# Building the sparse products of layer 0: late units split in two halves, another engine for clearing, stores in pieces, and one wide mask matmul

### Which function is being tuned?

```python
msgs = edge_weight[:, None] * x[dst]
agg = segment_sum(msgs, src, num_segments=6250)
x1 = layernorm(x + agg @ W0.T)
# layer 1 (a GCN with degrees of dst), layer 2 (weighted, with an MLP), layer 3 (GCN, layernorm), each
# as x = layernorm(x + layer(x))
```

### Which lines change?

- The units after the last weighted window are `halved`: 25 of a unit's 49 blocks go to PSUM bank 6 and are added by VectorE from PSUM, the other 24 go to bank 7, are copied by ScalarE as bf16 into one of two buffers, and are added by VectorE one unit later.
- Windows are cleared by one VectorE instruction over 128 x 6272 (times zero, in place) instead of four ScalarE instructions, and only where a later window uses the buffer. The first window keeps its ScalarE instructions. They are due one step earlier than the last ones of before.
- What passed 255 is no longer counted in each window: after the stage VectorE takes the maximum of the degrees `degB` from node 64 on, and five small instructions check the window bounds.
- Each store of a window to `Ad` or `Awd` is issued as seven DMAs of 896 columns.
- The mask `lowerb`, which was multiplied once for each of four 128-column slices, is multiplied once with a broadcast right side of 512 columns.

Left out below are the renamed waits that follow from these.

```diff
@@ -33,6 +33,9 @@
 ZL = 24
 ZM = 25
 LOADREGS = 14
+PIECES = 7
+PIECE = LAST // PIECES
+LEAST = 64
 TRING = 8
 SUMS = 8
...
@@ -101,16 +104,18 @@
 FIRST = {w: next(u for u in UNITS if u.w == w) for w in range(NWIN)}
 FINAL = {w: [u for u in UNITS if u.w == w][-1] for w in range(NWIN)}
 TURN = {w: i for i, w in enumerate(ORDER)}
+FIRSTHALF = 25
 for u in UNITS:
-    u.copied = TURN[u.w] > LASTHOT and u.at % 2 == 1
+    u.halved = TURN[u.w] > LASTHOT
+HALVED = [u for u in UNITS if u.halved]
+for i, u in enumerate(HALVED):
+    u.half = i
+turns = [(u, 0) for u in UNITS if not u.halved]
+for i, u in enumerate(HALVED):
+    turns += [(u, 0)] + [(HALVED[i - 1], 1)] * (i > 0)
+turns.append((HALVED[-1], 1))
 for u in UNITS:
-    u.copies = sum(q.copied for q in UNITS[:u.at])
-for u in UNITS:
-    u.turn = u.at
-    if u.copied and u.at + 1 < NU:
-        u.turn = u.at + 1
-    if u.at and UNITS[u.at - 1].copied:
-        u.turn = u.at - 1
+    u.turns = [turns.index((u, h)) for h in range(2) if (u, h) in turns]
 def lowest(g):
...
@@ -132,7 +137,12 @@
     return max((p for p in range(NWIN) if TURN[p] < TURN[w] and buffer_of(p) == buffer_of(w)), key=TURN.get, default=None)
-def cleared_at(w, i):
+def cleared_at(w, i=3):
+
+    return FINAL[w].step + 3 + (i // 2 if w == 0 else 0)
+
+
+def weights_cleared_at(w, i):
     return FINAL[w].step + 3 + i // 2
...
@@ -1092,11 +1102,15 @@
             if w < HWIN:
                 sp.wait_ge(s_aew, FINAL[w].hots + 1)
-                sp.dma_start(Awd[w, :, :], Aww).then_inc(s_aww, 16)
-            sp.wait_ge(s_ae, max(u.turn for u in UNITS if u.w == w) + 1)
+                for b in range(PIECES):
+                    part = slice(PIECE * b, PIECE * b + PIECE)
+                    sp.dma_start(Awd[w, :, part], Aww[:, part]).then_inc(s_aww, 16)
+            sp.wait_ge(s_ae, max(max(u.turns) for u in UNITS if u.w == w) + 1)
             if TURN[w] >= 2:
-                sp.wait_ge(s_aw[TURN[w] % 2], 16 * (TURN[w] // 2))
-            sp.dma_start(Ad[w, :, :], Aw[buffer_of(w)]).then_inc(s_aw[TURN[w] % 2], 16)
+                sp.wait_ge(s_aw[TURN[w] % 2], 16 * PIECES * (TURN[w] // 2))
+            for b in range(PIECES):
+                part = slice(PIECE * b, PIECE * b + PIECE)
+                sp.dma_start(Ad[w, :, part], Aw[buffer_of(w)][:, part]).then_inc(s_aw[TURN[w] % 2], 16)
         def transfers(p):
...
@@ -1116,12 +1130,13 @@
         def source_rows(i):
             if i >= 1:
                 pe.wait_ge(s_eq, i)
+            pe.matmul(PS[0].rearrange("p (j e) -> p j e", j=CG), lowerb[:, :], identb.unsqueeze(1).broadcast_to([128, CG, 128]),
+                      start=True, stop=False)
             for j in range(CG):
                 c = CG * (G0 + i) + j
                 o = PS[0][:, 128 * j:128 * j + 128]
-                pe.matmul(o, lowerb[:, :], identb[:, :], start=True, stop=False)
                 pe.matmul(o, srch[:, c:c + 1].broadcast_to([128, 128]), identb[:, :], start=False, stop=False)
-                last = pe.matmul(o, srcl[:, c:c + 1].broadcast_to([128, 128]), identb[:, :], start=False, stop=True)
+                last = pe.matmul(o, srcl[:, c:c + 1].broadcast_to([128, 128]), identb[:, :], start=False, stop=j == CG - 1)
             last.then_inc(s_sr, 1)
         def equals(i):
...
@@ -1277,12 +1294,22 @@
         def build_unit(u):
-            if u.at:
-                before = UNITS[u.at - 1]
-                if before.copied:
-                    s_ca.of(pe, ("unit", before.at))
-                else:
-                    pe.wait_ge(s_ae, before.turn + 1)
+            before = UNITS[u.at - 1] if u.at else None
+            if before:
+                pe.wait_ge(s_ae, before.turns[0] + 1)
+            if u.halved:
+                for half, (a, b) in enumerate(((0, FIRSTHALF), (FIRSTHALF, NT))):
+                    if half and before.halved:
+                        s_ca.of(pe, ("unit", before.at))
+                    if half:
+                        pe.wait_ge(s_aew, NUW)
+                    for i in range(u.k):
+                        p = u.place + i
+                        pe.wait_ge(s_ah, p + 1)
+                        last = pe.matmul(PS[6 + half][:, 0:(b - a) * u.n], ohs[:, p // CG % 3, :, p % CG],
+                                         ohk[:, p % OHRING, a * u.n:b * u.n], start=i == 0, stop=i == u.k - 1)
+                    last.then_inc(s_amw if half else s_am, 1)
+                return
             width = NT * u.n
             for i in range(u.k):
                 p = u.place + i
...
@@ -1306,14 +1333,14 @@
         def unit_copy(u):
-            if u.copied:
-                sc.wait_ge(s_am, u.at + 1)
-                for q in UNITS[:u.at]:
-                    if q.copied and q.copies == u.copies - 1:
-                        sc.wait_ge(s_ae, q.turn + 1)
-                s_ca.mark(("unit", u.at), sc.activation(ABW[:, 0:NT * u.n], AB[:, 0:NT * u.n], ACT.Identity))
-
-        def unit_out(u):
+            if u.halved:
+                sc.wait_ge(s_amw, NUW + u.half + 1)
+                if u.half >= 2:
+                    sc.wait_ge(s_ae, HALVED[u.half - 2].turns[1] + 1)
+                n = (NT - FIRSTHALF) * u.n
+                s_ca.mark(("unit", u.at), sc.activation(ABW[u.half % 2][:, 0:n], PS[7][:, 0:n], ACT.Identity))
+
+        def unit_out(u, half=0):
             q = u.at - FIRST[u.w].at
             if q % 8 == 0:
...
@@ -1326,20 +1353,25 @@
                 for s in s_zero:
                     s.by(v)
             else:
-                v.wait_ge(s_ae, u.turn)
-            if u.at - FIRST[u.w].at < 2 and user_before(u.w) is not None:
-                v.wait_ge(s_az, TURN[user_before(u.w)] + 1)
+                v.wait_ge(s_ae, u.turns[half])
+            if u.at - FIRST[u.w].at < 2 and user_before(u.w) == 0:
+                v.wait_ge(s_az, 1)
+            if u.at - FIRST[u.w].at < 2 and user_before(u.w):
+                s_xs.of(v, ("clear", user_before(u.w)))
             if u.at - FIRST[u.w].at < 2 and TURN[u.w] == LASTHOT + 2:
                 v.wait_ge(s_azw, HWIN)
-            if u.copied:
+            if half:
                 s_ca.of(v, ("unit", u.at))
-                got = ABW[:, 0:NT * u.n]
+                got = ABW[u.half % 2][:, 0:(NT - FIRSTHALF) * u.n]
             else:
                 v.wait_ge(s_am, u.at + 1)
-                got = AB[:, 0:NT * u.n]
+                got = AB[:, 0:(FIRSTHALF if u.halved else NT) * u.n]
             aw = slots(Aw[buffer_of(u.w)])
+            if u.halved:
+                aw = aw[:, FIRSTHALF:NT, :] if half else aw[:, 0:FIRSTHALF, :]
             v.tensor_tensor(aw, got.rearrange("p (b s) -> p b s", s=u.n), aw, ALU.add).then_inc(s_ae, 1)
-            spread.evicted.add(u.at)
+            if half or not u.halved:
+                spread.evicted.add(u.at)
             if u.hot:
                 if u.hots:
                     v.wait_ge(s_aew, u.hots)
...
@@ -1349,19 +1381,26 @@
                 aw = slots(Aww)
                 v.tensor_tensor(aw, PS[7][:, 0:NT * u.n].rearrange("p (b s) -> p b s", s=u.n), aw, ALU.add).then_inc(s_aew, 1)
-        def window_clear(w, i):
-
-            if w < HWIN and i in (0, 2):
-                sc.wait_ge(s_aww, 16 * (w + 1))
-                for b in (i, i + 1):
-                    done = sc.activation(Aww[:, 1568 * b:1568 * b + 1568], nought[:, 0:1].broadcast_to([128, 1568]), ACT.Identity)
-                if i == 2:
-                    done.then_inc(s_azw, 1)
-            sc.wait_ge(s_aw[TURN[w] % 2], 16 * (TURN[w] // 2 + 1))
-            part = Aw[buffer_of(w)][:, 1568 * i:1568 * i + 1568]
-            done = sc.activation(part, part, ACT.Relu, bias=neg255[:, 0:1], accum_out=full[:, 4 * w + i:4 * w + i + 1])
+        def weights_clear(w, i):
+
+            sc.wait_ge(s_aww, 16 * PIECES * (w + 1))
+            for b in (i, i + 1):
+                done = sc.activation(Aww[:, 1568 * b:1568 * b + 1568], nought[:, 0:1].broadcast_to([128, 1568]), ACT.Identity)
+            if i == 2:
+                done.then_inc(s_azw, 1)
+
+        def first_clear(i):
+
+            sc.wait_ge(s_aw[0], 16 * PIECES)
+            part = Aw[buffer_of(0)][:, 1568 * i:1568 * i + 1568]
+            done = sc.activation(part, part, ACT.Relu, bias=neg255[:, 0:1], accum_out=full[:, i:i + 1])
             if i == 3:
                 done.then_inc(s_az, 1)
+
+        def window_clear(w):
+
+            v.wait_ge(s_aw[TURN[w] % 2], 16 * PIECES * (TURN[w] // 2 + 1))
+            s_xs.mark(("clear", w), v.tensor_scalar(Aw[buffer_of(w)], Aw[buffer_of(w)], 0.0, None, ALU.mult))
         def dense_turn(t):
...
@@ -1494,22 +1532,25 @@
             link(v.tensor_scalar(ctl[0:1, 5:6], ctl[0:1, 5:6], 7, None, ALU.logical_shift_right))
             link(v.tensor_scalar(ctl[0:1, 5:6], ctl[0:1, 5:6], float(NG), 1.0, ALU.mult, ALU.add))
-        spread.evicted, spread.offs, spread.owed = set(), {}, []
+        spread.evicted, spread.offs = set(), {}
         def additions(us):
```

(48 more changed lines are left out.)

### What does the profiler show before the change?

One profiled execution on the slowest core, in us unless ns is written; L12 is line 12 of the kernel. 1 busy time (PEld: TensorE's weight loads), 2 busy tenths in 40 slices (PEclk: granted clock), 3 DMA queues, 4 the chain that ended last, 5 costly groups with the idle time before them and its releaser, 6 DMA issues.

```text
span 3720.8 us, 58479 instructions
## 1 busy us (share of the span) xinstructions
PE 2860.9 (77%) x18926; PEld 2095.1 (56%) x18926; DVE 1915.0 (51%) x6625; ACT 1262.0 (34%) x3464; POOL 2466.3 (66%) x2275
## 2 busy tenths in 40 slices
PE   3989878778887737799957895779876664799974
PEld 2767656556666626554436773356665553455553
DVE  6888777666667528422243334423354445122278
ACT  3565676667777716400050002500021113000035
POOL 2777777777666735577737775677777771777772
PEclk9999999899999958899958996589997887899987
DMA  7677677778878857778826774755554445777764
GB/s 269 83 146 129 100 149 147 145 156 173 162 164 181 158 132 245 210 229 238 238 67 175 221 227 118 225 178 184 169 147 128 138 143 184 252 227 222 221 195 142
DMA packets 499783, 652.63 MB, mean 175 GB/s; under 512 B 80686, under 2 KB 441564, under 8 KB 494748
## 3 DMA queue, kind: packets, MB, share of 16 engines
q0 software_dynamic: 153600, 258.41, 34.4%
q1 hardware_dynamic: 307130, 367.02, 30.8%
q10 hardware_dynamic: 38754, 23.48, 2.1%
HBM read 434.19 MB, written 214.52 MB: 174 GB/s over the span
## 4 chain that ended last, share of the span: by engine, by line
POOL 28%; PE 28%; issue 16%; DVE 11%; DMA 9%; ACT 6%; DVEq 1%; SPq 1%; ACTq 0%; POOLq 0%
POOL rows_buf L779 23%; PE PSA L811 9%; PE PSA L866 5%; DMA A<-rows_buf,big 4%; POOL A L1474 3%; PE PSA L1206 2%; PE PSA L1303 2%; DVE accT L1341 2%; PE PSA L1294 2%; ACT accT L1362 2%; DMA A<-accT 1%; POOL rows_buf L1874 1%; PE PSA L1190 1%; DVE big L1276 1%; PE PSA L663 1%
## 5 line engine op out<-in xcount | busy, mean ns | idle before, releaser
L1474 POOL DMA_INDIRECT A<-rows_buf,big x572 | 903.4, 1579 | 397.4 <-issue 139.0
L779 POOL DMA_INDIRECT rows_buf<-T,idx x888 | 848.8, 956 | 312.5 <-issue 269.5
L866 PE MATMUL PSA<-S,rows_buf 128*128 128x128 bf16 (+2 forms) x5904 | 577.0, 258 | 273.6 <-DMA rows_buf<-X,idx 136.3
L866 PEld LDWEIGHTS PSA<-S,rows_buf 128*128 128x128 bf16 (+2 forms) x5904 | 537.6, 147 | 345.1 <-issue 218.6
L928 DVE TENSOR_TENSOR accT<-PSA,accT 128x256 f32 (+2 forms) x354 | 132.6, 375 | 1013.4 <-PE PSA L866 998.8
L779 POOL DMA_INDIRECT rows_buf<-X,idx x528 | 507.2, 961 | 173.8 <-issue 157.8
L1294 PE MATMUL PSA<-big 128*128 128x512 bf16 (+5 forms) x796 | 214.6, 359 | 167.8 <-DVE accT L1341 110.0
L1341 DVE TENSOR_TENSOR accT<-PSA,accT 128x392 f32 (+4 forms) x283 | 225.9, 798 | 205.9 <-PE PSA L1294 124.6
L1206 PE MATMUL PSA<-XRS,rows_buf 128*128 128x256 f32 x1144 | 309.5, 395 | 0.0
L730 ACT ACTIVATE accT<-accT,vec 128x500 f32<-128x500 f32 (+3 forms) x26 | 17.7, 693 | 696.7 <-DVE accT L728 696.7
L1216 ACT ACTIVATE rows_buf<-PSA 128x512 f32<-128x512 f32 x286 | 167.7, 594 | 212.0 <-PE PSA L1206 183.3
(11 more groups left out here) (302 smaller groups left out, 5671.6 us busy)
## 6 DMA issues: line engine op xcount, KB each, us to landing
XRS<-Ad SPq DMA_DIRECT2D x144, 512.0 KB
Ad<-accT SPq DMA_DIRECT2D x28, 1568.0 KB, 6.9
rows_buf<-Ad SPq DMA_DIRECT2D x72, 512.0 KB
XRS<-in_xpad SPq DMA_DIRECT2D x192, 128.0 KB
XRS<-X SPq DMA_DIRECT2D x192, 128.0 KB, 2.6
A<-accT SPq DMA_DIRECT2D x3, 6272.0 KB
Awd<-accT SPq DMA_DIRECT2D x6, 3136.0 KB, 10.2
rows_buf<-T,idx POOLq DMA_INDIRECT x888
```

Of the source, the lines that this page charges most:

```text
L779: s_hg[i % RING].on(pool.indirect_dma_start(Gv(i % RING, j), None, table, bass.IndirectOffsetOnAxis(idx[:, c:c + 1], 0)), 16)
L866: last = pe.matmul(PS[i % 2][0:F, W * h:W * h + W], Gv(i % RING, j)[:, o:o + F], hits[:, i % SRING, j, :], start=j + part == 0, stop=j == ...
L1474: pool.indirect_dma_start(A, bass.IndirectOffsetOnAxis(tgt[:, c:c + 1], 0), G[:, i % RING, j, :], None, compute_op=ALU.add).then_inc(s_k[n ...
```

### What were the times without the change?

| | before |
|---|---|
| median of 3 runs | 3726.45 us |
| profiled execution, its own time | 3722.02 us |
| span of its profile | 3720.8 us |
| PE busy, share of the span | 2860.9 us, 77% |
| VectorE | 1915.0 us, 51% |
| ScalarE | 1262.0 us, 34% |
| GpSimd | 2466.3 us, 66% |
| granted TensorE clock, mean | 0.885 |
| DMA | 652.63 MB, mean 175 GB/s |

### What was predicted before the run?

The prediction took GpSimd's scatters to bound the kernel where the change acts. From 3726 us it subtracted 50 for waits on earlier scatters and 40 for waits on ScalarE and VectorE, and added 5: 3641 us, range 3580 to 3695.

### Did it help?

Slower: a run takes 1.3% more time than it did.

The changed kernel takes 3777.3 us (median of 6 runs, 3774.71 to 3782.79) against 3727.93 us for the kernel before on the same chip: ratio 1.0132, 95% interval 1.0119 to 1.0146. It was forecast at 3641 us.

A forecast was written before the change was run, and what follows sets the result against it.

The forecast's parts named there:

- strongest way to end slower: Seven times as many, shorter rows fill the DMA engines and long clears delay one-hots: 0.1 us more per scatter, 3780 us; slower 0.06.
- GpSimd's scatters bound the stage, so their waits can be subtracted: Between 76.3 and 1315.2 us, 572 scatters need 1063 of 1240 us; the other 177 us are waits of GpSimd.
- the 90 us of gain: In the scatter stage: 50 us from waits for earlier scatters and 40 us from waits for ScalarE and VectorE.
- stores in pieces return 50 us: At the window stores, shorter rows let scatters' packets in between, returning half of 100 us of waits for earlier scatters.
- a lighter ScalarE, the halves and one mask matmul return 40 us: In the scatter stage, 40 of 75 us of GpSimd's waits for ScalarE and VectorE are removed.
- 24 clears of at most 5 us each on VectorE reach the scatters little: Window clears on VectorE cost 120 us in all, but VectorE has about 30% of the stage idle.
- 5 us charged for what leaks from the clears and for the maximum behind the stage: Cost added for clears that reach the scatters and for the maximum over 6186 degrees after the stage: 5 us.

### Why was the prediction wrong?

**The main cause: each eight offsets are loaded into VectorE's registers twice.** The function that adds a unit starts with that load, and a halved unit calls it twice. The prediction never mentions this load: its sum put the cost of the second call at nothing, without a reason. Its strongest way to end slower named 3780 us, close to the measured 3777.3, but by luck. It blamed shorter rows that fill the DMA engines and long clears on VectorE; in the late steps the DMA engines were 71% busy instead of 81%, and a kernel with the pieces and the clears but without the halves took 3723.4 us. The loads among the late units (those after the last weighted window) went from 26 with 42.1 us to 51 with 126.7 us. With the second loads taken out and everything else kept, the kernel took 3733.7 us instead of 3777.3; with such loads added to the kernel before and nothing else, it went from 3729 to 3806.7 us. While one such load lasts, from 850.7 to 857.1 us, VectorE starts nothing new for 5.58 us, and behind the load stand the one-hots that ScalarE, TensorE and, through them, GpSimd need for the next step: ScalarE waits 4.21 us for them. The granted TensorE clock is not a second cause: between 840 and 1080 us it fell from 0.98 to 0.91, was 0.90 with the loads added to the kernel before, and came back to 0.97 when the second loads were taken out.

**Step: GpSimd's scatters bound the stage, so their waits can be subtracted.** This failed, and it is why the 90 us of gain did not come even without the loads. 572 scatters with their issue do need 1063 of 1240 us, but the rest is not a sum of independent delays. In the second half of the stage the chain that feeds the scatters (one-hots, matmuls, ScalarE's copies) is about as slow as they are; this is read from the exchange of waits in the next step, and no run speeds that chain up to test it. A wait of GpSimd that is taken away turns into a wait for that chain.

**Step: stores in pieces return 50 us.** The mechanism was right: with the pieces alone in the kernel before, the waits for earlier scatters fell from 118.5 to 65.4 us, 53 us. The time did not follow, 3737.8 us against 3731.0, since the waits for ScalarE rose from 120.0 to 183.0 us. The single waits were smaller than the 8 to 12 us that the prediction gives them: in the kernel before the longest wait for an earlier scatter is 8.2 us. In the changed kernel the pieces are worth 45 us, by 3822.2 us with whole stores against 3777.3. The waits for earlier scatters are 34 us longer with whole stores (88.9 us against 55.3) and the register loads 25 us (151.6 against 126.7). So part of what the pieces are worth there is relief for loads that the change itself added; how much, no run without the second loads and with whole stores tells.

**Step: a lighter ScalarE, the halves and one mask matmul return 40 us.** ScalarE did get 150 us lighter (108 of the 112 clears left it, not all 112), which is not what the stage waited for. The wide mask matmul saves no time: the four narrow ones, 222 ns each, overlap with their neighbours, so that one step's mask and source matmuls take 0.84 us before and 0.83 us after. The units of before put back into the changed kernel gave 3723.4 us, ratio 0.9986 with an interval that reaches 1.0001: pieces, clears on VectorE, the check by degrees and the mask together are worth 0.3% at the most. The halves, with each register load made once, are 10 us slower than those units, not faster. VectorE is busy longer with them, 189.6 against 181.5 us between 840 and 1080 us; that this is the reason is not shown.

**Step: 24 clears of at most 5 us each on VectorE reach the scatters little.** Right in kind and far too cautious in size: one takes 1.79 us (the median), 43 us in all.

**Step: 5 us charged for what leaks from the clears and for the maximum behind the stage.** From the last scatter's start to the end it is 2408.5 us against 2405.6 in one profile each. This is no measure of the maximum, since two kernels without it, the one before with the pieces alone and the one before with the loads added, have 2411.4 and 2410.6 us.

By differences of medians, from the kernel before: about +7 us for the pieces alone, -4 for the mask, -10 for the clears and the check, +10 for the halves and +44 for the second loads make +47, against a measured +49. By the intervals of the ratios each term is uncertain by some 4 to 7 us, so only the last stands far clear of it.

What stays open is which instruction sets the pace of the late steps once the loads are gone. Neither a lighter ScalarE nor quicker scatters moved it; no run took work from VectorE's stream alone.

### What carries over to other kernels?

Before a call is made twice, read all that the called function does and not only the instruction that is being split: a register load at its head is an unchanged line in the diff, is missing from the busy shares, and shows as "issue" idle time of the engine that makes it. Wait time of the busiest engine is an upper limit for a gain and not its size; ask what that engine would wait for next. And place a register load away from the start of a large store; the same loads ahead of a window's first addition stayed near 2 us. Where the engine waits anyhow should be a good place too, which was not tried here.

### What did the runs show of the hardware?

A load of registers can take far longer beside a store. The same eight offsets take about 2 us when they are loaded ahead of a window's first addition, and 3.7 to 6.4 us when they are loaded just behind the additions that release a 1.6 MB store; with that store issued as one DMA they take 4.98 to 7.5 us. That the store's traffic is the reason is inferred from that order in time and from the difference between pieces and whole stores. It is not the whole of it: in the kernel before, loads that start 2.7, 1.9 and 1.9 us after a window's store is issued take only 1.98, 1.92 and 1.84 us (at 272.1, 506.0 and 715.5 us), with the DMA engines full of the store's packets. In the kernel before with the loads added, one that starts 1.8 us after such an issue takes 7.13 us. What else it takes stays open. The Trainium skill's page "Runtime: NRT & Kernel Launch", in "Instruction fetch mechanics", puts a register load at about 200 ns per register. That makes 1.6 us for eight as an estimate; the 1.8 to 2.3 us that such loads take in this trace away from a store's start are somewhat above it, and the long ones of the changed kernel are two to four times the estimate.

A clear on VectorE also stretches a scatter on GpSimd. All 24 clears of the changed kernel, and then one of them beside the scatters of the same few us:

```profile
L1403 DVE TENSOR_SCALAR accT<-accT x24: 1772/1786/1975, 297.6 to 1252.7; 128x6272 bf16<-128x6272 bf16 x24
...
1008.22 1.77 DVE L1403 TENSOR_SCALAR accT<-accT 128x6272 bf16<-128x6272 bf16 x1
```

```profile
1007.11 2.97 POOL L1512 DMA_INDIRECT A<-rows_buf,big  x1 [2.06 <-ACT rows_buf L1231]
1010.38 1.55 POOL L1512 DMA_INDIRECT A<-rows_buf,big  x1 [0.30 <-issue]
```

19 of the 572 scatters take over 2.2 us in the changed kernel, and every one of the 19 overlaps a clear. No scatter takes that long in the kernel before, where the longest is 2.06 us, nor in the kernel before with the pieces alone (2.06 us). GpSimd's time in scatters goes from 903.4 to 925.9 us. The Trainium skill's page "SBUF — State Buffer", in "SBUF: two separate sides", says that VectorE in its two-port performance modes holds a pair of ports that GpSimd needs to write DMA descriptors. The trace agrees with it: the scatter that overlaps a 1.77 us clear takes 1.43 us more than the usual 1.54. It did not cost time that can be seen: with the units of before, the kernel with the clears on VectorE and the check by degrees has a ratio of 0.9986 to the kernel before, and the one with pieces and wide mask whose clears stay on ScalarE has 1.0014.
